# Attention and feed-forward on eight cores: where TensorE's filler products stand in the first unit, and on how many rows

## The chip, the cores and the metric

One Trainium2 chip, all 8 of its NeuronCores. Each core works on one of the eight sequences alone; nothing is exchanged. The time is device microseconds of the slowest core. The cores form two dies (0 to 3 and 4 to 7).

TensorE (PE) multiplies, PEld are its weight loads, VectorE (DVE), ScalarE (ACT) and GpSimd (POOL) work on the results, SyncE (SP) issues most DMAs. TensorE writes into eight PSUM banks. Its granted clock is shown as a share of 2.4 GHz; 0.50 is 1.2 GHz.

## What is computed

A transformer layer with the norms behind the additions, on an input of 8 sequences x 512 rows x 128 features, with 16 heads of 8 features:

```python
qkv = q @ in_w.T + qkv_bias
scores = jnp.einsum('bhsd,bhtd->bhst', qh, kh) / scaling
weights = jax.nn.softmax(scores, axis=-1)
out = jnp.einsum('bhst,bhtd->bhsd', weights, vh)
x = _layernorm(x + out @ out_w.T + out_b)
h = jax.nn.silu(x @ wg.T) * (x @ wu.T)      # 384 hidden features, weights int / 127
x = _layernorm(x + h @ wd.T)
```

## The kernel before

A core's 512 rows are cut into two halves of 256, its 16 heads into four groups of four; a half and a group make a unit, so there are 8 units (`UNITS`). A unit has 8 tiles (`TILES`): first scores 128 rows by 512 keys, second scores the same products turned around.

For each tile the kernel makes two kinds of score product. The *first score* (`score_a`, L294, product in L311) puts 128 rows x 512 keys of one head into one of three banks `ps_a`; VectorE takes the row maxima (`maxima`, L743, reduction in L748) and frees the bank. When a unit's maxima are there, GpSimd splits them into two bf16 parts (`split_maxima`, L933), TensorE turns them (`turn_shift`, L362, product in L371), ScalarE copies them, and a DMA on SP's queue writes them as extra rows into the stack of queries (`fill_shift`, L220). The *second score* (`score_b`, L314, products in L334) then yields scores with the maximum already taken off, keys on partitions, as two products of 256 columns in a bank `ps_b`; ScalarE takes the exponential (L638). `weigh_values` (L343, products in L357) multiplies with the values, in fp32, into `ps_o`.

Each score product uses 64 of the array's 128 rows: head `j` of a group works on rows 0 to 63 if `j` is even and on 64 to 127 if it is odd (`hh` = 0 or 1). So scores alternate between the halves. First score n and second score m have `hh` = n mod 2 and m mod 2.

Order on TensorE is written out by hand. After the projections come 11 first scores ahead of everything (`LEAD`), then the main loop over steps m (L497): in step m the first scores from `scored_by(m)` up to `scored_by(m + 1)`, which are two in steps 0 to 5 (n = 11 + 2m and 12 + 2m) and one from step 6 on, then second score m. Steps 0 to 7 are the first unit. `turn_shift` of unit 1 stands in step 3 behind that step's second first score (`FIRST_SHIFT_AT`), and waits for GpSimd. In step 8 the first two groups of value products of unit 0 follow the second score, which itself waits for the DMA of unit 1's shifts.

*Fillers* are products of zeros, `warm`, whose result nobody reads. `keep_warm_in` (L257, product in L260) issues them with all 128 rows and 512 columns. Eight run at the very start, one or two follow each of the 11 first scores, and in steps 1 to 3 (`WARM_STEPS`, used in L500) one stands in front of each first score, writing to `ps_o`, which is not used before step 8. Steps 0 and 4 to 7 have none.

Of the kernel before, what the change touches and what calls it, by code (L numbers as in the profile page):

```python
# [25 lines left out]
P = 128  # L26
# [22 lines left out]
HEAD_ROWS = HD * SLOTS  # L49
# [2 lines left out]
BANKS = 3  # L52
LEAD, GROWTH = 11, 6
DIRECT = (0,)
SPREAD_AT, FILL, WARM_STEPS = 9, 1, (1, 4)
FIRST_SHIFT_AT = (3, 1)
SHIFT_AT, KEEP_SHIFT_AT, LAST_SHIFT_AT = 2, 1, 1
KEEP_AT, TURN_AT, FINISH_AT = 3, 6, 7
# [10 lines left out]
def build_program():  # L69
# [10 lines left out]
    with ExitStack() as ctx:  # L80
        def sb(name, shape, dt=F32):
            return ctx.enter_context(nc.sbuf_tensor(name, shape, dt))
# [21 lines left out]
        warm = sb("warm", [P, S], BF16)  # L104
# [26 lines left out]
        ps_o = ctx.enter_context(nc.psum_tensor("ps_o", [P, S], F32))  # L131
# [45 lines left out]
        def b_bank(m):  # L177

            if m in A_BANKS:
                return ps_a[:, A_BANKS[m], :]  # L180
            return ps_b[:, (m if m < WIDE_FROM + BANKS else m - WIDE_FROM - BANKS - len(A_BANKS)) % BANKS, :]

        def b_bank_free(m):

            if m in A_BANKS:
                return a_reduced, UNITS * TILES - BANKS + A_BANKS[m]
            return exp_done, m - BANKS + 1 - (len(A_BANKS) if WIDE_FROM + BANKS < m < WIDE_FROM + 2 * BANKS + len(A_BANKS) else 0)

        def place(u):

            return divmod(u, G)

        def head(g, j):

            return (J * g + j) // 2, j % 2

        def scored_by(m):

            return min(UNITS * TILES, LEAD + m + min(m, GROWTH))
# [54 lines left out]
        def _(pe):  # L254
            pe.wait_ge(warm_set, 1)

            def keep_warm_in(bank, count):  # L257

                for _ in range(count):
                    pe.matmul(bank, warm[:, 0:P], warm[:, :], start=True, stop=True)  # L260

            keep_warm_in(ps_a[:, 0, :], 8)
            pe.wait_ge(first_loaded, 16)
            pe.wait_ge(xT_loaded, 16)
# [9 lines left out]
            for part, ready in enumerate((k_first, k_second, k_split)):  # L274
                pe.wait_ge(ready, 2)
                for p in range(2):
                    last = pe.matmul(ps_a[:, 2 * p, :], pick[:, 1, p, part, :], k_parts[:, K_SLOT[part], :],  # L277
                                     start=(part == 0), stop=(part == PARTS - 1))
# [3 lines left out]
            for p in range(2):  # L282
                for part in range(PARTS):
                    last = pe.matmul(ps_a[:, 1, cols[p]], pick[:, 0, p, part, :],
                                     q_parts[:, Q_SLOT[part], cols[0]],
                                     start=(part == 0), stop=(part == PARTS - 1))
            last.then_inc(q_picked, 1)
            pe.wait_ge(later_loaded, 16)
            for t in range(KT):
                last = pe.matmul(ps_m[:, t * P:(t + 1) * P], xT[:, t * P:(t + 1) * P], later[:, WV:WV + P],  # L290
                                 start=True, stop=True)
            last.then_inc(v_made, 1)

            def score_a(n):  # L294

                u, a = divmod(n, TILES)
                (half, g), (t, j) = place(u), divmod(a, J)
                p, hh = head(g, j)
                rows = slice(HEAD_ROWS * hh, HEAD_ROWS * (hh + 1))
                if n < BANKS:  # L300

                    pe.wait_ge(k_stacked[p], 1)
                    pe.wait_ge(q_stacked, 1)
                elif u > 0 and t == 0 and j % 2 == 0:
                    pe.wait_ge(q_filled[half][p], 16)
                    if half == 0:
                        pe.wait_ge(k_filled[p], 16)
                if n >= BANKS:

                    pe.wait_ge(a_reduced, n - BANKS + 1)  # L310
                pe.matmul(ps_a[:, n % BANKS, :], q_stack[rows, half, g, j // 2, P * t:P * (t + 1)],  # L311
                          k_stack[rows, p, :], start=True, stop=True).then_inc(a_scored, 1)

            def score_b(m):  # L314

                u, b = divmod(m, TILES)
                (half, g), (kp, j) = place(u), divmod(b, J)
                p, hh = head(g, j)
                rows = slice(HEAD_ROWS * hh, HEAD_ROWS * (hh + 1))
                if u in DIRECT:  # L320
                    if b < 2:
                        pe.wait_ge(shift_filled[u], hh + 1)
                elif b == 0:
                    pe.wait_ge(shift_filled[u], 16)
                if m >= BANKS:

                    pe.wait_ge(*b_bank_free(m))
                else:

                    pe.wait_ge(*((k_rested, 1), (k_rested, 2), (q_rested, 1))[m])  # L330
                if u < UNITS - 1:
                    for i in range(2):
                        k0 = P * (2 * kp + i)
                        last = pe.matmul(b_bank(m)[:, HALF * i:HALF * (i + 1)], k_stack[rows, p, k0:k0 + P],  # L334
                                         q_stack[rows, half, g, j // 2, :], start=True, stop=True)
                else:
                    t = kp
                    for kt in range(KT):
                        last = pe.matmul(b_bank(m)[:, P * kt:P * (kt + 1)], k_stack[rows, p, P * kt:P * (kt + 1)],
                                         q_stack[rows, half, g, j // 2, P * t:P * (t + 1)], start=True, stop=True)  # L340
                last.then_inc(b_scored, 1)

            def weigh_values(u, kt):  # L343
                half, g = place(u)
                kp, i = divmod(kt, 2)
                if i == 0:
                    pe.wait_ge(exp_done, TILES * u + J * (kp + 1))
                if kt == 0:
                    pe.wait_ge(v_filled, g + 1)
                    if u == 0:  # L350

                        pe.wait_ge(q_rested, 2)
                    else:

                        pe.wait_ge(o_kept, u)
                for j in range(J):
                    last = pe.matmul(ps_o[OROWS * j:OROWS * (j + 1), 0:HALF], v_ones[:, g, kt, j, :],  # L357
                                     probs[:, u % 2, kp, j, HALF * i:HALF * (i + 1)], start=(kt == 0), stop=(kt == KT - 1))
                if i == 1:
                    last.then_inc(pv_done, 1)  # L360

            def turn_shift(u, free):  # L362

                pe.wait_ge(max_split, 2 * u + 2)
                pe.wait_ge(*free)
                if u in DIRECT:
                    for n in range(TILES // 2):
                        last = pe.matmul(ps_m[:, P * n:P * (n + 1)], max_spread[:, n, :], ident_bf[:, :],  # L368
                                         start=True, stop=True)
                else:  # L370
                    last = pe.matmul(ps_m[0:SHIFT_ROWS, 0:P], max_parts[:, u % 2, :, :, :]  # L371
                                     .rearrange("p h c n -> p (h c n)"), ident_bf[:, :], start=True, stop=True)
                last.then_inc(shift_turned, 1)
# [12 lines left out]
            def turn_outputs(u, free):  # L386
                pe.wait_ge(o_kept, u + 1)
                pe.wait_ge(*free)
                for t in range(NT):
                    last = pe.transpose(ps_m[:, t * P:(t + 1) * P], o_raw[:, u % 2, t * P:(t + 1) * P], ident)  # L390
                last.then_inc(o_turned, 1)
# [11 lines left out]
            def turn_rows(free):  # L403
                pe.wait_ge(o_rows_made, G)
                pe.wait_ge(*free)
                for t in range(NT):
                    last = pe.transpose(ps_m[:, t * P:(t + 1) * P], o_rows[:, 0, t, :], ident)
                last.then_inc(rows_turned, 1)
# [88 lines left out]
            for m in range(WIDE_FROM):  # L497
                u, s = divmod(m, TILES)
                for i, n in enumerate(range(scored_by(m), scored_by(m + 1))):
                    if WARM_STEPS[0] <= m < WARM_STEPS[1]:  # L500
                        keep_warm_in(ps_o[:, :], 1)
                    score_a(n)
                    if (m, i) == FIRST_SHIFT_AT:
                        turn_shift(1, (shift_filled[0], 2))
                if m == WIDE_FROM - 1:
                    for kt in (0, 1):
                        weigh_values(u, kt)
                score_b(m)
                if s == 0 and u >= 1:
                    for kt in (0, 1):  # L510
                        weigh_values(u - 1, kt)
                if s == SHIFT_AT and u >= 1:
                    turn_shift(u + 1, (shift_kept, 1) if u == 1 else (o_rows_made, u - 1))
                if s == 3 and u >= 1:
                    for kt in (2, 3):
                        weigh_values(u - 1, kt)
                if (u, s) == (G + 1, 3):
                    turn_rows((shift_kept, u + 1))
                if s == TURN_AT and u >= 1:
                    turn_outputs(u - 1, (rows_kept, 1) if u == G + 1 else (shift_kept, u + 1))  # L520
# [476 lines left out]
```

## Time and profile before

| | before |
|---|---|
| median of 3 runs | 85.85 us (85.69 to 86.2) |
| profiled execution | 85.93 us |
| its span, slowest of 8 cores | 84.3 us (81.6 to 84.3) |
| TensorE busy | 76.4 us (91%) |
| VectorE busy | 59.5 us (71%) |
| ScalarE busy | 52.4 us (62%) |
| GpSimd busy | 13.6 us (16%) |

The page shows the slowest core, core 7 here. TensorE's busy time includes fillers, and its products overlap in the pipeline, so a busy TensorE is not one at its peak. A core's times count from its own first instruction.

### The profile page before, as it was taken

The page shows a single profiled execution, that of the slowest core. Times are in us where ns is not written, and L with a number is a line of the kernel's source. Part 1 is how long each engine was busy: PE and PEld are TensorE (multiplying, and loading weights), DVE is VectorE, ACT ScalarE, POOL GpSimd, SP SyncE. Part 2 cuts the span into 40 slices and gives each one's busy share as a digit, 9 for nine tenths or more (in the row PEclk, how much of TensorE's full clock was granted, in tenths as well). Part 3 has the DMA queues.
Part 4 walks back from the last instruction along what each step waited for, and adds up shares of the span by engine and source line. Part 5 has one row for each costly group of instructions (what it writes and reads, how often), then busy time and mean ns, then how long its engine had stood idle before and what let it go on. Part 6 is the DMA issues. An engine that isn't in the chain of part 4 may idle for free.

```text
span 84.3 us, 2363 instructions; the slowest of 8 cores (81.6 to 84.3 us)
## 1 busy us (share of the span) xinstructions
PE 76.4 (91%) x665; PEld 40.4 (48%) x665; DVE 59.5 (71%) x138; ACT 52.4 (62%) x109; POOL 13.6 (16%) x44
## 2 busy tenths in 40 slices
PE   2999799999997999999999999999999899989920
PEld 1356362333333334444444544455555766889910
DVE  3204969997999928989989899875654236644670
ACT  2407676508237719969789699687969692213830
POOL 5500003950010100100100101001060000333300
PEclk9999999999999569999999999999999999999995
DMA  0899527875001200201103000000000000000022
GB/s 0 209 197 281 185 39 118 165 125 113 4 8 23 45 0 2 62 8 27 37 0 64 8 2 0 4 14 0 6 0 8 0 0 0 0 8 0 0 62 62
DMA packets 4455, 3.97 MB, mean 47 GB/s; under 512 B 604, under 2 KB 3932, under 8 KB 4444
## 3 DMA queue, kind: packets, MB, share of 16 engines
q1 hardware_dynamic: 4300, 3.57, 18.9%
q10 hardware_dynamic: 144, 0.26, 1.2%
q8 instruction: 6, 0.10, 0.5%
q14 instruction: 5, 0.04, 0.2%
HBM read 1.84 MB, written 0.26 MB: 25 GB/s over the span
## 4 chain that ended last, share of the span: by engine, by line
PE 78%; DVE 9%; issue 6%; ACT 3%; DVEq 0%; ACTq 0%
PE ps_o L357 17%; PE ps_a L311 16%; PE ps_b L334 8%; DVE neg_max L748 6%; PE ps_a L260 4%; PE ps_b L260 4%; PE ps_m L390 3%; PE ps_o L381 3%; PE ps_b L267 2%; ACT probs L638 2%; PE ps_a L479 2%; PE ps_b L453 2%; PE ps_a L277 1%; PE ps_b L443 1%; PE ps_o L468 1%
## 5 line engine op out<-in xcount | busy, mean ns | idle before, releaser
L748 DVE TENSOR_REDUCE neg_max<-ps_a 128x1 f32<-128x512 f32 x64 | 40.4, 681 | 5.1 <-PE ps_a L311 4.6
L638 ACT ACTIVATE probs<-ps_b 128x512 f32<-128x512 f32 x62 | 33.6, 599 | 8.9 <-PE ps_b L334 6.8
L311 PE MATMUL ps_a<-k_stack,q_stack 64*128 64x512 bf16 x64 | 22.0, 389 | 1.1 <-DVE neg_max L748 0.3
L334 PE MATMUL ps_b<-q_stack,k_stack 64*128 64x256 bf16 x108 | 18.1, 277 | 0.0
L357 PE MATMUL ps_o<-probs,v_ones 128*32 128x256 f32 x224 | 15.9, 402 | 0.0
L311 PEld LDWEIGHTS ps_a<-k_stack,q_stack 64*128 64x128 bf16 x64 | 5.9, 94 | 13.5 <-issue 12.6
L357 PEld LDWEIGHTS ps_o<-probs,v_ones 128*32 128x32 f32 x224 | 6.4, 112 | 5.4 <-issue 3.3
L334 PEld LDWEIGHTS ps_b<-q_stack,k_stack 64*128 64x128 bf16 x108 | 6.2, 95 | 2.7 <-issue 1.3
L942 POOL CAST max_parts<-neg_max 128x8 bf16<-128x8 f32 x7 | 1.3, 189 | 36.1 <-DVE neg_max L748 36.1
L260 PE MATMUL ps_a<-warm 128*128 128x512 bf16 x8 | 3.6, 625 | 1.6 <-DVE warm L704 1.6
L260 PE MATMUL ps_b<-warm 128*128 128x512 bf16 x12 | 4.5, 389 | 0.0
L716 DVE SCALAR_TENSOR_TENSOR k_rest<-ps_b,first,k_parts 128x256 f32<-128x256 f32 x2 | 1.0, 484 | 4.8 <-ACT k_parts L598 4.8
L949 POOL TENSOR_TENSOR var_eps<-mean_var,eps 128x1 f32<-128x1 f32 x6 | 1.1, 190 | 15.6 <-DVE mean_var L790 15.6
L952 POOL TENSOR_TENSOR rstd<-var_eps,minus_half 128x1 f32<-128x1 f32 x6 | 3.3, 551 | 0.9
L598 ACT ACTIVATE k_parts<-ps_b,first 128x256 bf16<-128x256 f32 x2 | 1.0, 476 | 3.7 <-PE ps_b L267 3.7
L645 ACT CAST q_stack<-ps_m 2x512 bf16<-2x512 f32 x2 | 1.2, 576 | 3.2 <-PE ps_m L368 3.2
L390 PE MATMUL ps_m<-later,o_raw 128*128 128x128 f32 x14 | 3.0, 296 | 0.1
L652 ACT CAST shift_parts<-ps_m 16x128 bf16<-16x128 f32 x6 | 1.4, 241 | 2.3 <-PE ps_m L371 2.3
L666 ACT ACTIVATE silu<-ps_b 128x256 f32<-128x256 f32 x2 | 0.8, 385 | 3.0 <-PE ps_b L446 3.0
L260 PEld LDWEIGHTS ps_a<-warm 128*128 128x128 bf16 x8 | 1.0, 136 | 3.2 <-issue 3.2
L381 PE MATMUL ps_o<-probs,v_ones 128*32 128x128 f32 x64 | 2.2, 275 | 0.3 <-ACT probs L638 0.3
L915 POOL TENSOR_TENSOR q_parts<-q_rest,q_parts 128x256 bf16<-128x256 f32 x1 | 0.7, 669 | 10.8 <-ACT q_parts L602 10.8
(134 smaller groups left out, 101.2 us busy)
## 6 DMA issues: line engine op xcount, KB each, us to landing
q_stack<-q_parts SPq DMA_DIRECT2D x14, 64.0 KB, 2.3
k_stack<-k_parts SPq DMA_DIRECT2D x6, 128.0 KB, 3.5
w_int<-ffn_in SPq DMA_DIRECT2D x1, 576.0 KB, 7.9
pick<-pick_in SPq DMA_DIRECT2D x1, 384.0 KB, 5.5
later<-later_in SPq DMA_DIRECT2D x1, 256.5 KB, 6.2
xT<-xT_in ACTq DMA_DIRECT2D x1, 256.0 KB, 3.9
x_rows<-rows_in SPq DMA_DIRECT2D x1, 192.0 KB, 8.0
first<-first_in SPq DMA_DIRECT2D x1, 129.5 KB, 3.7
```

The lines of the kernel that those rows point to most:

```text
L260: pe.matmul(bank, warm[:, 0:P], warm[:, :], start=True, stop=True)
L267: pe.matmul(ps_b[:, n, 0:HALF], first[:, WK:WK + P], xT[:, cols[n]], start=True, stop=True).then_inc(k_made, 1)
L311: pe.matmul(ps_a[:, n % BANKS, :], q_stack[rows, half, g, j // 2, P * t:P * (t + 1)], k_stack[rows, p, :], start=True, stop=True).then_inc ...
L334: last = pe.matmul(b_bank(m)[:, HALF * i:HALF * (i + 1)], k_stack[rows, p, k0:k0 + P], q_stack[rows, half, g, j // 2, :], start=True, stop ...
L357: last = pe.matmul(ps_o[OROWS * j:OROWS * (j + 1), 0:HALF], v_ones[:, g, kt, j, :], probs[:, u % 2, kp, j, HALF * i:HALF * (i + 1)], start ...
L381: last = pe.matmul(ps_o[OROWS * j:OROWS * (j + 1), 0:P], v_ones[:, g, kt, j, :], probs[:, (UNITS - 1) % 2, t, j, P * kt:P * (kt + 1)], sta ...
L390: last = pe.transpose(ps_m[:, t * P:(t + 1) * P], o_raw[:, u % 2, t * P:(t + 1) * P], ident)
L453: pe.matmul(gate_banks[t][:, P * c:P * (c + 1)], w_ffn[:, 0, c * P:(c + 1) * P], x1T[:, 1, P * t:P * (t + 1)], start=True, stop=True).then ...
L479: last = pe.matmul(y2[1][t], last_hidden[:, t, c * P:(c + 1) * P], w_ffn[:, 2, c * P:(c + 1) * P], start=False, stop=(c == C - 1))
L638: act.activation(probs[:, u % 2, kp, j, :], b_bank(m), ACT.Exp, scale=SCORE_SCALE).then_inc(exp_done, 1)
L748: dve.tensor_reduce(neg_max[:, u % 2, j % 2, at:at + 1], ps_a[:, n % BANKS, :], AX.X, ALU.max, negate=True).then_inc(a_reduced, 1)
L952: pool.tensor_tensor(rstd[:, half, t:t + 1], var_eps[:, half, t:t + 1], minus_half[:, 0:1], ALU.pow).then_inc(ready, 1)
```

## The change

`WARM_STEPS` goes from (1, 4) to (0, 8): steps 0 to 7. The fillers in front of first scores go away (six full-row products in all). In each of the eight steps two fillers follow the second score instead. They use rows 64 to 127 alone, with the same 512 columns, the same zeros and the same bank `ps_o`; the new function takes the half as an argument, always 1 here. Nothing waits for them and they wait for nothing themselves. The fillers at the start and in the lead stay as they are.

```diff
-SPREAD_AT, FILL, WARM_STEPS = 9, 1, (1, 4)
+SPREAD_AT, FILL, WARM_STEPS = 9, 1, (0, 8)
...
+            def keep_rows_warm_in(bank, hh):
+
+                rows = slice(HEAD_ROWS * hh, HEAD_ROWS * (hh + 1))
+                pe.matmul(bank, warm[rows, 0:P], warm[rows, :], start=True, stop=True)
+
...
             for m in range(WIDE_FROM):
                 u, s = divmod(m, TILES)
                 for i, n in enumerate(range(scored_by(m), scored_by(m + 1))):
-                    if WARM_STEPS[0] <= m < WARM_STEPS[1]:
-                        keep_warm_in(ps_o[:, :], 1)
                     score_a(n)
...
                 score_b(m)
+                if WARM_STEPS[0] <= m < WARM_STEPS[1]:
+                    for _ in range(2):
+                        keep_rows_warm_in(ps_o[:, :], 1)
```

## Rows read from the trace of the kernel before

**Rows 1.** Page, part 2: busy tenths in 40 slices, TensorE and its granted clock.

```profile
PE   2999799999997999999999999999999899989920
...
PEclk9999999999999569999999999999999999999995
```

**Rows 2.** List of cores: span, mean granted clock; one core of each sort and pair.

```profile
core 1: 82.0 us, clock 0.992
core 2: 84.0 us, clock 0.968
core 3: 82.0 us, clock 0.988
...
core 7: 84.3 us, clock 0.968
```

**Rows 3.** Busy us by stretch, core 7: PE, PEld, DVE, ACT, POOL, then PEclk, DMA, GB/s.

```profile
20.50:24.50 4.00, 4.00 (x18) 1.30 (x18) 3.93 (x8) 1.09 (x2) 0.39 (x2) 1.00 0.04 10
24.50:27.80 3.30, 2.65 (x18) 1.19 (x17) 3.30 (x7) 2.58 (x6) 0.00 (x0) 0.99 0.12 26
27.80:31.20 3.40, 3.40 (x25) 1.22 (x25) 1.64 (x3) 1.39 (x3) 0.39 (x2) 0.50 0.08 17
31.20:33.00 1.80, 1.80 (x26) 0.77 (x25) 1.80 (x3) 1.70 (x4) 0.00 (x0) 1.00 0.00 0
```

**Rows 4.** The same view, core 1, the same places of the program.

```profile
23.50:26.80 3.30, 2.67 (x17) 1.18 (x17) 3.30 (x7) 2.55 (x6) 0.00 (x0) 1.00 0.12 25
26.80:30.20 3.40, 3.37 (x45) 1.63 (x45) 2.89 (x6) 2.60 (x7) 0.39 (x2) 1.00 0.08 17
```

**Rows 5.** Timeline (start, length, engine, line, operation): first second score, cores 1, 2, 3, 7.

```profile
18.96 0.38 PE L334 MATMUL ps_b<-q_stack,k_stack 64*128 64x256 bf16 x2
...
19.63 0.38 PE L334 MATMUL ps_b<-q_stack,k_stack 64*128 64x256 bf16 x2
...
18.94 0.38 PE L334 MATMUL ps_b<-q_stack,k_stack 64*128 64x256 bf16 x2
...
19.92 0.38 PE L334 MATMUL ps_b<-q_stack,k_stack 64*128 64x256 bf16 x2
```

**Rows 6.** Timeline: VectorE's maxima, two lines of core 7, then core 1.

```profile
19.43 10.00 DVE L748 TENSOR_REDUCE neg_max<-ps_a 128x1 f32<-128x512 f32 x16 [0.51 <-PE ps_a L311]
...
31.20 1.89 DVE L748 TENSOR_REDUCE neg_max<-ps_a 128x1 f32<-128x512 f32 x3 [1.76 <-PE ps_a L311]
...
28.98 3.31 DVE L748 TENSOR_REDUCE neg_max<-ps_a 128x1 f32<-128x512 f32 x5 [0.51 <-PE ps_a L311]
```

**Rows 7.** Timeline, core 7, step 1: filler, first score, filler.

```profile
20.23 0.39 PE L260 MATMUL ps_o<-warm 128*128 128x512 bf16 x1
...
20.55 0.39 PE L311 MATMUL ps_a<-k_stack,q_stack 64*128 64x512 bf16 x1
...
20.87 0.39 PE L260 MATMUL ps_o<-warm 128*128 128x512 bf16 x1
```

**Rows 8.** Timeline, core 7, bare part: first and second scores; below, one 256-column product.

```profile
26.00 0.37 PE L311 MATMUL ps_a<-k_stack,q_stack 64*128 64x512 bf16 x1 [0.32 <-DVE neg_max L748]
...
26.12 0.38 PE L334 MATMUL ps_b<-q_stack,k_stack 64*128 64x256 bf16 x2
...
26.60 0.37 PE L311 MATMUL ps_a<-k_stack,q_stack 64*128 64x512 bf16 x1
...
33.17 0.27 PE L334 MATMUL ps_b<-q_stack,k_stack 64*128 64x256 bf16 x1
```

**Rows 9.** Timeline, core 7, step 3: GpSimd's split, turn, second score, next first scores.

```profile
23.63 0.20 POOL L944 TENSOR_TENSOR max_parts<-neg_max,max_parts 128x8 bf16<-128x8 f32 x1
...
24.30 0.22 PE L371 MATMUL ps_m<-ident_bf,max_parts 128*16 128x128 bf16 x1
...
24.45 0.39 PE L334 MATMUL ps_b<-q_stack,k_stack 64*128 64x256 bf16 x2
...
24.67 0.39 PE L311 MATMUL ps_a<-k_stack,q_stack 64*128 64x512 bf16 x2
```

**Rows 10.** Timeline, value products behind step 8: core 7 with its first score, core 1.

```profile
27.79 0.58 PE L311 MATMUL ps_a<-k_stack,q_stack 64*128 64x512 bf16 x1
...
28.63 1.93 PE L357 MATMUL ps_o<-probs,v_ones 128*32 128x256 f32 x16
...
27.49 1.07 PE L357 MATMUL ps_o<-probs,v_ones 128*32 128x256 f32 x16
```

## The prediction

> **What bounds the kernel now.** I read four views in this order. First the 40 slices of the page [rows 1]: TensorE is busy almost everywhere, so its share alone says nothing; but the clock line has a hole in two slices near the middle. Next the list of cores [rows 2]: the time is that of the slowest core, and the cores fall into two sorts. Cores 0, 2, 5 and 7 take 84.0 to 84.3 us at a mean clock near 0.97, the other four 81.6 to 82.0 us at 0.99 (one line for each sort of pair stands there; 0 and 5 read like 7, 4 and 6 like 1). Third, the busy times by stretch on a core of either sort. Core 7 [rows 3] runs at 1.00 up to about 27.8 us, at 0.50 (1.2 GHz) from there to about 31.2 us, then at 1.00 (2.4 GHz). Core 1 [rows 4] is at 1.00 in the same stretch of the program. Ahead of the fall core 7 ran the bare part of the first unit: steps 4 to 7, which have no fillers, with TensorE busy 2.65 of 3.30 us on products of 64 rows. Core 1 ran the same bare part (2.67 of 3.30 us) and kept its clock. So the bare part is just enough on four cores and just too little on the other four; which cores they are depends on something that differs between cores.
>
> What the fall costs I work out twice. From cores: the two sorts do not reach the first second score together, because core 7 is late from the start (19.92 us against 18.96 on core 1 [rows 5]). From that product to the end core 7 takes 84.3 - 19.92 = 64.38 us and core 1 82.0 - 18.96 = 63.04, so the fall costs 1.34 us; by cores 2 and 3 it is (84.0 - 19.63) - (82.0 - 18.94) = 1.31. From the engine that is starved: VectorE's maxima wait 1.76 us behind the fall on core 7 and 0.51 us at the same place on core 1 [rows 6], which is 1.25 of it. The remaining 0.96 us between cores 7 and 1 is there before the first unit begins, and the change doesn't touch it.
>
> **The change part by part.** The profiled execution took 85.93 us, its span 84.3 us, so 1.6 us lie around the span; the median of the three runs is 85.85, 0.08 below. I sum against the profiled one and take the 0.08 off at the end.
>
> *Removed: six full-row fillers, two in each of steps 1 to 3.* On core 7 a filler, the first score and the next filler start 0.32 us apart [rows 7], so two scores take 1.29 us with their fillers, 0.64 each. In the bare part first scores start 0.60 us apart [rows 8], which is what VectorE's reduction allows. Sixteen maxima take 10.00 us there [rows 6], 0.625 each, so at most 16 x 0.025 = 0.40 us could come back if VectorE ran at 0.60 throughout.
>
> *Moved: the turn of the shifts of unit 1 in step 3.* GpSimd has its maxima split at 23.63 + 0.20 = 23.83 us on core 7, but the turn starts at 24.30, queued behind a filler and a score [rows 9]. Without the fillers it can start near 24.0, 0.3 us earlier. The copy by ScalarE and the shift's DMA that follow, and the second score of step 8 that waits for that DMA, come earlier by the same 0.3.
>
> *Added: sixteen 64-row fillers, two behind the second score in each of steps 0 to 7, all on rows 64 to 127.* No row shows one. The nearest are scores on the same rows: two 256-column products together take 0.38 us [rows 8] and one is 0.27 (the second starts 0.11 behind the first), so 512 columns occupy these rows for about 0.22 us, two fillers for 0.44. Scores on the other half run beside them: in the bare part the second score starts 0.12 us behind a first score of 0.37 us that works on the other 64 rows [rows 8]. Rows 64 to 127 then hold, in a step with two maxima, one first score (0.22), the second score in every other step (0.11 on average) and two fillers (0.44): 0.77 of the 1.20 us that VectorE needs. VectorE hides them in steps 0 to 5. Steps 6 and 7 have one maximum each, 0.60 us, and hold 0.22 + 0.44 = 0.66 on those rows: 0.06 over in each, 0.12 in all. In step 3 the fillers are queued behind the turn: 24.0 + 0.15 (turn) + 0.22 (second score) + 0.44 = 24.8 us for the next first score, against 24.67 now [rows 9], 0.13 late. That gives back what was won ahead of it. If none of this were hidden, see the third rival.
>
> Adding up without the clock: between -0.40 (all of VectorE's slack comes back) and +0.30 (0.13 + 0.12, and a little for the loads). I take 0.0: the pace won in steps 1 to 3 is lost again behind the turn, and the value products of step 8 stay where they are.
>
> A rule of the Trainium skill speaks against this part (TensorE: Matmul & The Clock Gate, Part 3, "The mechanism"): a weight load overlaps running products only when its row group differs. Both fillers are on one row group, so by it their loads would show. Here the rows disagree: the two products of a second score are on one row group with two loads, and the second starts 0.11 us behind the first. By the rule the sum would go to the third rival's time.
>
> *The clock.* Whether 64-row fillers keep it up is the one large unknown. Below lies the bare part, which lost the clock on four cores and kept it on four; above lie steps 1 to 3 with full-row fillers, where the stretch reads 1.00 [rows 3]. The new steps are the bare ones and two products more in each, and steps 1 to 3 with half the filler rows. I go with the upper end: bare is already enough on half of the cores, and every step now has more than that. The gain is then 1.31 to 1.34 us, on every one of the four cores, which the slowest core needs.
>
> Sum: 85.93 - 1.34 + 0.0 = 84.6, against the median 85.85 - 1.34 = **84.5 us**. The slowest core would still be one of those that start late.
>
> **The rivals.** *The clock falls all the same, and the fillers stay hidden.* For it: half the array may be too little, and steps 1 to 3 get thinner. Against it: the four cores that survive the bare part. Time: 85.85, between 85.5 and 86.05. A rule of the skill points this way (the same page, "Why this matters for your kernels": the clock drops when TensorE idles between bursts): by it the fall isn't a matter of thin products, and fillers would change nothing, 85.85. But the longest idle time of TensorE in the bare part is 0.32 us [rows 8] and core 7 fell; the trace is against it.
>
> *It falls, and fillers at half clock stand in front of the value products: slower.* The fall on core 7 comes at about 27.8 us, when the pair of step 7 would be running (the score of step 8 starts at 27.79 now [rows 10]). Behind the fall two fillers take 0.88 us instead of 0.44, and the next score and 16 value products, 1.93 us at the low clock against 1.07 [rows 10], queue behind them. What is left of the pair at the fall, 0.2 to 0.9 us, adds to the time: 86.05 to 86.75, some 86.4. It decides if the fall comes before that pair ends.
>
> *The fillers aren't hidden, though the clock stays.* The nearest row for a filler whose load shows is 0.32 us [rows 7]. Two take 0.64; steps 6 and 7 then hold 0.64 + 0.32 = 0.96 against 0.60, 0.36 too much in each, and step 3 is 0.2 later still: 0.9 in all. With 0.2 as the least: 84.7 to 85.4, some 85.1. Against it: rows 8 show loads hidden on the same row group.
>
> **How the numbers follow.** Forecast 0.73; falls and hidden 0.08; falls and slower 0.08; clock kept but fillers not hidden 0.11. About 0.5% (0.43 us) is what a measurement of this kernel can tell from no change. Faster means below 85.42: the forecast and nearly all of the last rival, 0.83. Within 0.5%: the hidden fall, 0.08 and a little, 0.09. Slower, above 86.28: 0.08. The range: below, 84.5 - 0.40 for VectorE's slack and 0.1 for the spread of the runs, 84.0; above, it takes in the third rival, 85.4, and leaves out the two falls.
>
> **What would show it.** The list of cores should have all eight near 0.99, and spans that differ only by the late start: 82.0 for the early ones, about 83.0 for core 7's sort. The stretch behind step 8 should read 1.00 on every core, and VectorE's wait there some 0.5 us on all. The turn of step 3 should come 0.3 us earlier, and scores on rows 0 to 63 should start while fillers run. I am wrong if a core still shows 0.50 in the first or second unit, or if VectorE waits longer than 0.6 us ahead of the maximum behind the first value products.

## The result: 3.4% slower, and the profile after

The changed kernel takes 88.77 us (median of 4 runs, 88.45 to 88.92) against 85.87 us of the kernel before: a ratio of 1.034, 95% interval 1.026 to 1.042. The forecast was 84.5 us, with a range of 84.0 to 85.4.

The page of the changed kernel, its part 2, answers to [rows 1]:

```profile
PEclk9999999999955556999999999999999999999995
```

The hole in the clock is wider and lies earlier: it opens at slice 12 instead of 14, and is five slices wide instead of two. The list of cores shows who has it; [rows 2] answers to it:

```profile
core 0: 81.8 us, clock 0.989
core 1: 86.7 us, clock 0.930
...
core 4: 85.1 us, clock 0.949
core 5: 82.3 us, clock 0.992
...
core 7: 86.9 us, clock 0.931
```

Cores 0, 5 and, not shown, 2 end at 81.7 to 82.3 us, as those that kept their clock did before. Cores 1 and 7, and like them 3 and 6, end at 86.6 to 86.9 with a mean clock of 0.93; core 4 lies between. Which cores fall differs from execution to execution, but in each one on record some core ends at 86.9 us or more, with a mean clock of 0.93 on at least one. The busy times by stretch, core 7 first and core 0 below it (PE, PEld, DVE, ACT, POOL, then PEclk, DMA, GB/s; [rows 3] and [rows 4] answer to them):

```profile
20.00:23.60 3.60, 2.81 (x15) 1.01 (x14) 3.60 (x7) 1.11 (x2) 0.39 (x2) 1.00 0.06 13
23.60:27.30 3.70, 3.69 (x16) 1.84 (x17) 2.40 (x5) 1.82 (x4) 0.00 (x0) 0.51 0.14 29
27.30:31.20 3.90, 3.90 (x20) 1.48 (x22) 2.44 (x4) 1.79 (x3) 0.39 (x2) 0.50 0.04 10
31.20:33.90 2.70, 2.70 (x23) 0.97 (x22) 0.86 (x2) 0.74 (x2) 0.00 (x0) 0.50 0.00 0
```

```profile
22.70:26.40 3.70, 3.34 (x24) 1.93 (x25) 3.28 (x6) 2.30 (x5) 0.00 (x0) 1.00 0.13 27
26.40:30.30 3.90, 3.90 (x51) 1.83 (x48) 3.38 (x7) 3.02 (x7) 0.40 (x2) 1.00 0.06 11
```

Core 7 is at 1.00 up to 23.6 us, that is to the middle of step 3, and at 0.50 from there to 33.9: about 10.2 us at 1.2 GHz instead of 3.4, and 4.1 us earlier. Core 0 goes through the same places at 1.00. From the first second score to the end core 0 takes 81.8 - 18.60 = 63.2 us, as good as core 1 before (63.04), and core 7 takes 86.9 - 19.44 = 67.5. So the fall now costs 4.3 us where it cost 1.34, and the difference, 2.9 us, is as large as the whole loss by medians (88.77 - 85.87 = 2.90).

The timeline of core 7 through it (start, length, engine, line, operation):

```profile
19.44 0.27 PE L339 MATMUL ps_b<-q_stack,k_stack 64*128 64x256 bf16 x1
...
20.89 0.59 PE L265 MATMUL ps_o<-warm 64*128 64x512 bf16 x2
...
22.83 0.37 PE L316 MATMUL ps_a<-k_stack,q_stack 64*128 64x512 bf16 x1 [0.22 <-DVE neg_max L754]
23.15 0.20 POOL L950 TENSOR_TENSOR max_parts<-neg_max,max_parts 128x8 bf16<-128x8 f32 x1
...
23.61 0.25 PE L376 MATMUL ps_m<-ident_bf,max_parts 128*16 128x128 bf16 x1 [0.40 <-POOL max_parts L950]
...
25.47 1.06 PE L265 MATMUL ps_o<-warm 64*128 64x512 bf16 x2
...
25.78 2.57 DVE L754 TENSOR_REDUCE neg_max<-ps_a 128x1 f32<-128x512 f32 x4 [1.30 <-PE ps_a L316]
...
28.46 1.06 PE L265 MATMUL ps_o<-warm 64*128 64x512 bf16 x2
...
29.74 1.06 PE L265 MATMUL ps_o<-warm 64*128 64x512 bf16 x2
...
30.59 0.63 PE L316 MATMUL ps_a<-k_stack,q_stack 64*128 64x512 bf16 x1
...
31.15 1.93 PE L362 MATMUL ps_o<-probs,v_ones 128*32 128x256 f32 x16
```

and two lines and the first second score of core 0:

```profile
18.60 0.27 PE L339 MATMUL ps_b<-q_stack,k_stack 64*128 64x256 bf16 x1
...
27.34 1.07 PE L362 MATMUL ps_o<-probs,v_ones 128*32 128x256 f32 x16
...
28.84 1.29 DVE L754 TENSOR_REDUCE neg_max<-ps_a 128x1 f32<-128x512 f32 x2 [0.52 <-PE ps_a L316]
```

Read it in three pieces. At full clock the pair is hidden, as forecast: the two fillers at 20.89 take 0.59 us for both, so the second starts 0.22 behind the first, and VectorE does not notice. Step 3 shows what the old fillers had covered: TensorE issues its second first score at 22.83, then stands idle 0.40 us until GpSimd's split (23.15 + 0.20) lets the turn start at 23.61, and there the clock falls. From then on a pair lasts 1.06 us. In steps 6 and 7 the pairs start 29.74 - 28.46 = 1.28 us apart, where VectorE needs 0.60 a maximum, so TensorE is the bound, with work that nobody reads. VectorE waits 1.30 us in step 4 already. The value products start 31.15 - 19.44 = 11.71 us behind the first second score, on core 0 27.34 - 18.60 = 8.74: 2.97 late. The low clock then also slows them (1.93 us against 1.07) and what follows.

### The profile page after: what moved, and what is told of

Read it like the earlier page. It is cut to its first block, busy times and chain, and to the rows that moved or that the text cites. A ratio compares the mean times of both kernels' runs of the same rounds, so it can differ in the third digit from the quotient of the medians.

```text
span 86.9 us, 2383 instructions; the slowest of 8 cores (81.7 to 86.9 us)
## 1 busy us (share of the span) xinstructions
PE 78.8 (91%) x675; PEld 41.9 (48%) x675; DVE 59.7 (69%) x138; ACT 52.7 (61%) x109; POOL 13.6 (16%) x44
## 4 chain that ended last, share of the span: by engine, by line
PE 83%; DVE 5%; issue 5%; ACT 3%; POOL 0%; DVEq 0%; ACTq 0%; POOLq 0%
PE ps_a L316 17%; PE ps_o L362 16%; PE ps_b L339 10%; PE ps_o L265 4%; PE ps_a L260 4%; PE ps_b L260 4%; PE ps_m L395 3%; PE ps_o L386 2%; DVE neg_max L754 2%; PE ps_b L272 2%; ACT probs L644 2%; PE ps_a L484 2%; PE ps_b L458 2%; PE ps_a L282 1%; PE ps_m L376 1%
## 5 line engine op out<-in xcount | busy, mean ns | idle before, releaser
L644 ACT ACTIVATE probs<-ps_b 128x512 f32<-128x512 f32 x62 | 33.8, 600 | 11.7 <-PE ps_b L339 10.0
L316 PE MATMUL ps_a<-k_stack,q_stack 64*128 64x512 bf16 x64 | 23.0, 413 | 0.8 <-DVE neg_max L754 0.4
L339 PE MATMUL ps_b<-q_stack,k_stack 64*128 64x256 bf16 x108 | 18.9, 291 | 0.0
L265 PE MATMUL ps_o<-warm 64*128 64x512 bf16 x16 | 7.1, 537 | 0.0
L265 PEld LDWEIGHTS ps_o<-warm 64*128 64x128 bf16 x16 | 1.9, 128 | 1.3 <-issue 0.8
```

What stands on the lines that cost most here:

```text
L265: pe.matmul(bank, warm[rows, 0:P], warm[rows, :], start=True, stop=True)
L644: act.activation(probs[:, u % 2, kp, j, :], b_bank(m), ACT.Exp, scale=SCORE_SCALE).then_inc(exp_done, 1)
```

## The experiments

Two theories on why the clock fell earlier. *Rows*: the six fillers of steps 1 to 3 were the same number of columns on all 128 rows, and half of the rows is too little there. *Place*: they stood in front of first scores, and without them TensorE is idle in front of the turn and behind VectorE. A second question is what the loss consists of: the fall itself, or the pairs that run behind it.

**All rows, at the new place.** The changed kernel with the old kind of filler:

```diff
-                        keep_rows_warm_in(ps_o[:, :], 1)
+                        keep_warm_in(ps_o[:, :], 1)
```

> The fillers of the changed kernel, at the same place and in the same number (two behind the second score of steps 0 to 7), on all 128 rows. Theory 'rows': half-row products let the clock fall early (23.7 us on core 7 of the changed kernel); with full rows all cores keep 1.00 through the first unit. The switches between 64 and 128 rows then cost some 0.3 to 0.5 us in steps 6 and 7, which have one maximum each: 84.6 to 85.4 us. Theory 'place': taking the fillers away from in front of the first scores leaves TensorE idle in steps 1 to 3 (0.40 us ahead of the turn of step 3 on core 7), and that let the clock fall; then it falls near 23.5 us here too, full-row fillers run at 1.2 GHz, and the time is 88 us or more.

85.39 us, ratio 0.994 (0.991 to 0.997). The list of cores, one of the highest and the lowest:

```profile
core 4: 82.6 us, clock 1.000
core 5: 83.7 us, clock 0.989
```

All eight read 0.988 or more, in the profiled run and in the seven others; nothing fell in the first unit. TensorE is idle for 0.40 us in front of the turn of step 3 here too, so that by itself does not lose the clock. The switches between products of 64 and of 128 rows put the time at the upper end of what was expected. The timeline of core 0, the pair behind step 5 and the first scores of steps 6 to 8:

```profile
26.76 0.60 PE L260 MATMUL ps_o<-warm 128*128 128x512 bf16 x2
...
27.30 0.39 PE L316 MATMUL ps_a<-k_stack,q_stack 64*128 64x512 bf16 x1
...
28.16 0.39 PE L316 MATMUL ps_a<-k_stack,q_stack 64*128 64x512 bf16 x1
...
29.02 0.39 PE L316 MATMUL ps_a<-k_stack,q_stack 64*128 64x512 bf16 x1
```

First scores are 0.86 us apart instead of 0.60 (by the start of the value products, 29.34 - 19.81 = 9.53 us behind the first second score, the whole unit is 1.0 us later than in the fastest version below). The next score starts 0.54 us behind the start of a pair, where 0.44 would be two products of 0.22: the switch from 128 to 64 rows costs 0.10. The Trainium skill has the rule (TensorEngine Tiling (Array Packing), Key Properties: a change of tiling mode drains the engine); the trace agrees.

**Half the rows, at the old place, nothing else.** The kernel before with the new function in place of the old one:

```diff
...
                     if WARM_STEPS[0] <= m < WARM_STEPS[1]:
-                        keep_warm_in(ps_o[:, :], 1)
+                        keep_rows_warm_in(ps_o[:, :], 1)
```

> The kernel before with its six fillers of steps 1 to 3 at their old place (one in front of each first score) on rows 64 to 127 alone; no others. 'Rows': the clock falls early, near 23.5 us, on the cores that start late; steps 4 to 7 are bare, so it costs less than in the changed kernel: 86.3 to 88 us. 'Place': the fillers stand where they stood, the clock falls where it fell before, near 27.8 us: 85.9 us, within 0.3.

85.95 us, ratio 1.001 (0.998 to 1.003). By the time 'place' would be right, but the list of cores speaks for 'rows' (the highest and the lowest):

```profile
core 4: 83.3 us, clock 0.980
...
core 7: 84.4 us, clock 0.949
```

All eight cores have lost the clock (none above 0.980; before, four stood at 0.99 [rows 2]), though no filler has moved, and core 7 loses it at about 24.5 us instead of 27.8. What I had not expected is that it costs so little. With bare steps behind the fall 1.2 GHz is nearly enough: the value products of core 7 start 8.64 us behind its first second score, before 28.63 - 19.92 = 8.71 [rows 5, 10]. Part of that will be a gain ahead of the fall, where half rows need no switches; at full clock it is worth 0.2 us (8.31 us on core 1 of the fourth cell of the table below, 27.49 - 19.18, against 8.53 with full rows in front).

**No fillers in the main loop.**

```diff
-SPREAD_AT, FILL, WARM_STEPS = 9, 1, (1, 4)
+SPREAD_AT, FILL, WARM_STEPS = 9, 1, (0, 0)
```

> No fillers in the main loop at all. Both theories expect an early fall, near 23.5 us on cores that start late. It parts the price of the fall from the price of the fillers that run at low clock behind it: if the sixteen half-row products behind the fall cost nothing, the time is that of the changed kernel, 88.8 us; if they are what TensorE is bound by at 1.2 GHz, 86.3 to 87.5 us, and the low clock lasts shorter than the 10.2 us of core 7 in the changed kernel.

85.93 us, ratio 1.001 (0.997 to 1.004): as fast as the kernel before. Two of the list of cores, then core 2 by stretch and its first second score:

```profile
core 2: 84.1 us, clock 0.935
core 3: 83.9 us, clock 0.932
```

```profile
21.90:25.60 3.70, 2.90 (x13) 1.12 (x13) 3.23 (x6) 1.76 (x4) 0.39 (x2) 0.51 0.03 8
25.60:29.50 3.90, 3.90 (x28) 1.26 (x29) 2.77 (x5) 2.28 (x4) 0.40 (x2) 0.50 0.17 34
```

```profile
18.60 0.38 PE L334 MATMUL ps_b<-q_stack,k_stack 64*128 64x256 bf16 x2
```

Every core falls, core 2 at about 21.9 us, and its clock stays low as long as in the changed kernel (10.2 us on four cores, 0.93 in the mean; 6.8 us on the other four, 0.96). By the median such a low clock costs no more than the short one of the kernel before. But the median hides a part of its price: the four cores with the long low clock are the four that start earliest, core 2 with its first second score at 18.60 us, where core 7 of the changed kernel has it at 19.44. From there to the end core 2 takes 84.1 - 18.60 = 65.5 us, and cores that keep their clock 63.0 in the kernel before and 63.2 in the changed one. So a long low clock without fillers costs some 2.3 us, more than the 1.34 of the short one, but not the 4.3 of the changed kernel. The expected 86.3 to 87.5 was still too high.

**Pairs in steps 0 to 3 alone.**

```diff
-SPREAD_AT, FILL, WARM_STEPS = 9, 1, (0, 8)
+SPREAD_AT, FILL, WARM_STEPS = 9, 1, (0, 4)
```

> The changed kernel with its half-row pairs in steps 0 to 3 alone; steps 4 to 7 are bare. Everything ahead of the fall is the changed kernel's. Theory 'fillers behind the fall': the low clock alone costs what it costs without fillers (85.9 us with none at all), and the rest of the changed kernel's loss is the pairs of steps 4 to 7 that run at 1.2 GHz and make TensorE late; then this gives 85.8 to 86.8 us though the clock falls as early, near 23.5 us on late cores. Rival 'the early fall itself': the loss comes from falling 4 us earlier, whatever follows; then 88 us or more.

87.24 us, ratio 1.013 (1.010 to 1.017): between the two. Core 2 falls at the same place as core 7 of the changed kernel. Its line in the list of cores, and its timeline:

```profile
core 2: 85.7 us, clock 0.936
```

```profile
19.39 0.27 PE L339 MATMUL ps_b<-q_stack,k_stack 64*128 64x256 bf16 x1
...
24.16 0.63 PE L265 MATMUL ps_o<-warm 64*128 64x512 bf16 x1
...
26.58 0.58 PE L316 MATMUL ps_a<-k_stack,q_stack 64*128 64x512 bf16 x1 [0.52 <-DVE neg_max L754]
...
29.22 1.93 PE L362 MATMUL ps_o<-probs,v_ones 128*32 128x256 f32 x16
```

The pair of step 3 (its first filler at 24.16) runs behind the fall; then the steps are bare, and the first score at 26.58 is one that waits for VectorE again. The value products start 29.22 - 19.39 = 9.83 us behind the first second score, 1.88 earlier than with the pairs of steps 4 to 7. By the end 1.2 us of it are left: from its first second score core 2 takes 85.7 - 19.39 = 66.3 us, core 7 of the changed kernel 67.5. The clock comes back at about the same time on both (33.8 and 33.9 us), with more work left in the changed kernel; that this makes up the 0.7 us is argued, not measured. By medians 88.77 - 87.24 = 1.5 us are the pairs of steps 4 to 7 and 87.24 - 85.93 = 1.3 us those of steps 0 to 3, which would leave nothing for the longer low clock. Core by core, all three at 10.2 us of low clock, the loss falls into three parts instead: 67.46 - 66.31 = 1.15 us for the pairs of steps 4 to 7, 66.31 - 65.50 = 0.81 for those of steps 0 to 3, and 65.50 - 63.20 = 2.30 for the low clock itself, 0.96 more than the 1.34 of the kernel before. Together that is the 2.9. The middle cut is rough, because without fillers the low clock begins earlier in the unit.

**Old fillers, and pairs in steps 4 to 7 only.** This undoes what the change removes and keeps what it adds to the bare part.

```diff
...
                 score_b(m)
+                if 4 <= m < 8:
+                    for _ in range(2):
+                        keep_rows_warm_in(ps_o[:, :], 1)
```

> The kernel before with its six full-row fillers, and two half-row fillers behind the second score in the bare steps 4 to 7 alone. If half-row pairs are enough where the bare part lost the clock on four cores (the step of the prediction that is in doubt, without the loss in steps 1 to 3): 1.00 on all cores and 84.5 to 84.8 us. If they are too thin there as well: 0.50 from near 27.8 us on the late cores, the pair of step 7 at half clock, 86.0 to 86.8 us.

84.46 us, ratio 0.986 with a wide interval (0.969 to 1.003); so once more:

> The old six full-row fillers and half-row pairs in steps 4 to 7 once more, for an interval: 84.3 to 84.8 us, 0.98 to 0.985 of the kernel before.

84.52 us, ratio 0.983 (0.980 to 0.985). Two of the list of cores, then core 4 by stretch and three lines of its timeline:

```profile
core 4: 82.6 us, clock 0.997
...
core 6: 81.8 us, clock 0.988
```

```profile
24.20:27.50 3.30, 3.00 (x24) 1.80 (x24) 3.30 (x7) 2.46 (x6) 0.00 (x0) 1.00 0.12 24
27.50:31.00 3.50, 3.50 (x48) 1.64 (x45) 2.99 (x6) 2.70 (x7) 0.39 (x2) 1.00 0.10 18
```

```profile
19.66 0.38 PE L339 MATMUL ps_b<-q_stack,k_stack 64*128 64x256 bf16 x2
...
28.19 1.07 PE L362 MATMUL ps_o<-probs,v_ones 128*32 128x256 f32 x16
...
29.68 1.89 DVE L756 TENSOR_REDUCE neg_max<-ps_a 128x1 f32<-128x512 f32 x3 [0.51 <-PE ps_a L316]
```

In the profiled run nothing falls, late core or early. The value products start 28.19 - 19.66 = 8.53 us behind the first second score, as on core 1 before (27.49 - 18.96 = 8.53 [rows 5, 10]), and VectorE waits 0.51 us behind them: eight half-row fillers cost nothing at full clock. This is what the prediction forecast for the whole change, and it is faster than either kernel.

**Rows and place, each alone.** Full rows in steps 1 to 3 but behind the second score, half-row pairs in steps 4 to 7:

```diff
-SPREAD_AT, FILL, WARM_STEPS = 9, 1, (0, 8)
+SPREAD_AT, FILL, WARM_STEPS = 9, 1, (1, 8)
...
-                        keep_rows_warm_in(ps_o[:, :], 1)
+                        if m < 4:
+                            keep_warm_in(ps_o[:, :], 1)
+                        else:
+                            keep_rows_warm_in(ps_o[:, :], 1)
```

> Fillers in pairs behind the second score, as in the changed kernel, but on all rows in steps 1 to 3, on half the rows in steps 4 to 7, none in step 0. It parts rows from place in steps 1 to 3. If the rows of the fillers in steps 1 to 3 are what kept the clock: 1.00 through the first unit on all cores, 84.4 to 84.9 us, as with the old fillers plus pairs. If their place in front of the first scores is: the clock falls near 23.5 us on late cores, 87.5 us or more.

84.79 us, ratio 0.987 (0.984 to 0.989); a late core by stretch:

```profile
20.20:24.20 4.00, 3.33 (x17) 1.19 (x16) 4.00 (x8) 1.18 (x3) 0.39 (x2) 1.00 0.04 9
24.20:27.50 3.30, 3.00 (x21) 1.37 (x21) 2.67 (x5) 2.27 (x5) 0.00 (x0) 1.00 0.16 34
```

And half rows in steps 1 to 3 in front of the first scores, pairs in steps 4 to 7 (the version with old fillers and pairs, its old fillers replaced one for one by `keep_rows_warm_in`):

> The fourth of the table rows x place: half-row fillers in steps 1 to 3 at the old place, in front of first scores, and half-row pairs in steps 4 to 7. Theory 'rows': the clock falls near 23.5 us on late cores and the pairs behind it run at 1.2 GHz, 87 us or more, though no filler has moved. Theory 'place': the clock stays at 1.00 and the time is 84.4 to 84.9 us, as with full rows in front.

87.89 us (87.81 to 88.10, five runs) beside 85.94 of the kernel before. Two of the list of cores, then core 4 by stretch:

```profile
core 1: 82.0 us, clock 0.993
...
core 4: 86.2 us, clock 0.933
```

```profile
20.00:23.30 3.30, 3.07 (x15) 1.02 (x13) 3.30 (x7) 1.04 (x2) 0.39 (x2) 1.00 0.06 13
23.30:27.00 3.70, 3.46 (x18) 1.91 (x19) 3.24 (x6) 2.20 (x5) 0.00 (x0) 0.53 0.10 20
27.00:30.00 3.00, 3.00 (x13) 1.09 (x10) 1.82 (x3) 1.36 (x3) 0.39 (x2) 0.50 0.11 23
```

With this the table is full. Fillers in steps 1 to 3, pairs in steps 4 to 7 in all four (the changed kernel, bottom right, has a pair in step 0 as well; all rows in its place kept the clock in the first experiment):

| | in front of first scores | behind the second score |
|---|---|---|
| all rows | 84.52, no fall | 84.79, no fall |
| half the rows | 87.89, falls | 88.77, falls |

Whether any core falls, rows decide and place does not. Nor does TensorE's busy time in steps 1 to 3 part them: all rows behind the second score keep it busy 3.33 of 4.00 us and the clock stays, half rows in front 3.07 of 3.30 and it falls. Whether place has a part in how many cores fall isn't shown: with half rows in front two of eight fell in the profiled run (0 and 4) and three to five in the others, with half rows behind five, and two to six in the others. The time is that of the slowest core, so one is enough.

**How much the bare part needs.** The old fillers in steps 1 to 7:

```diff
-SPREAD_AT, FILL, WARM_STEPS = 9, 1, (1, 4)
+SPREAD_AT, FILL, WARM_STEPS = 9, 1, (1, 8)
```

> The kernel before with its full-row fillers in front of first scores in steps 1 to 7 instead of 1 to 3. The clock stays at 1.00 on all cores; each full-row filler switches the array between 64 and 128 rows, 0.32 us from start to start, so steps 6 and 7 need 0.86 us against 0.60, some 0.5 us late in all: 84.8 to 85.3 us, slower than with half-row pairs in steps 4 to 7 (84.46).

85.24 us, ratio 0.991 (0.989 to 0.994), all cores at 0.99 or more: the clock is kept, and the full-row fillers take back half of the gain. The value products of core 7 start 29.25 - 19.94 = 9.31 us behind its first second score, against 8.53 with the pairs. That the loss would lie in steps 6 and 7, at 0.86 us each, was wrong: first scores start 0.64 to 0.65 us apart there. And the old fillers with a single half-row filler in each of steps 4 to 7:

> The old six full-row fillers and one half-row filler instead of two behind the second score in steps 4 to 7. Full rows ahead keep the clock until step 4; if one half-row product a step is enough from there on, 84.3 to 84.7 us on all cores at 1.00; if it is too little, the clock falls near 27.8 us on late cores as in the kernel before, with one product at half clock ahead of the value products: 85.8 to 86.4 us.

84.58 us, ratio 0.988 (0.983 to 0.992), all cores at 0.993 or more in the profiled run. One is enough where full rows stand ahead of it.

## Why the prediction was wrong

**What bounds the kernel** held: the fall of the clock in the first unit is worth 1.3 us, and a kernel without it takes 84.5 us, which is what the old fillers plus pairs take.

**The sum without the clock** held. Forecast were 0.0 us, between -0.40 and +0.30. Core 0 of the changed kernel, which keeps its clock, needs 63.2 us from its first second score, core 1 before 63.04: 0.1 to 0.2. The turn of step 3 starts 23.61 - 19.44 = 4.17 us behind the first second score, before 24.30 - 19.92 = 4.38: earlier, though 0.21 rather than 0.3. The third rival, fillers whose loads show, fell with it: the second filler of a pair starts 0.22 us behind the first. Its price, 0.32 us from a filler to a score [rows 7], was that of a switch between 128 and 64 rows. The rule of the Trainium skill that a load overlaps running products only when its row group differs (TensorE: Matmul & The Clock Gate, Part 3, "The mechanism") does not hold in these traces: both fillers of the pair have a load of their own, on one row group.

**The step that failed** is this one: "I go with the upper end: bare is already enough on half of the cores, and every step now has more than that." The first half is wrong. Bare was not enough by itself on half of the cores. Those cores lived on the full-row fillers ahead: with half rows at the same place all eight fell, and with none all eight fell too. The second half is true to the letter, since every step has more than a bare one, and it did not help: steps 0 to 3 had their pairs, and on core 7 the clock fell in step 3, at 23.6 us. What these steps had lost, half the rows of the fillers in steps 1 to 3, I had written down beside it and not weighed. What I took for a lower bound of the new kernel was a mixture of full-row fillers and bare steps, and the change takes part of that mixture away.

**The slower rival** had the mechanism, fillers at half clock in front of the value products, and 0.08 for it. Its size was off, 86.05 to 86.75 against 88.77, because it kept the fall at 27.8 us, where only the pair of step 7 is left. The fall came at 23.6, so the pairs of steps 3 to 7 ran behind it, core by core 1.2 us for steps 4 to 7 and some 0.8 for those of steps 0 to 3, of which on core 7 only step 3's ran behind it (no kernel parts that step from the others). The low clock also lasted 10.2 us instead of 3.4, which is the other 1.0. My sum had 0.77 of 1.20 us filled on rows 64 to 127 at full clock; at half clock the same step holds 1.54. A row for it was there: the same kind of score took 0.37 us at 2.4 GHz [rows 8] and 0.58 at 1.2 [rows 10].

What stays open: why some cores pass a stretch at full clock and others fall in it, and why it stays low longer on some than on others. That late starters fall more often is seen in both kernels (in the changed one the three that kept their clock have three of the four earliest first second scores), but without fillers it is the four earliest that fall first and stay low longest, and nothing here changes a core's start alone. Nor was it tried to give step 3 alone its old fillers back, or to put half-row fillers on rows 0 to 63.

## What to carry to other kernels

A filler that holds the clock has two prices: what it takes at full clock, and what it takes once the clock has fallen in spite of it. Work out the second as well, because weak fillers that fail are worse than none (88.8 us against 85.9 here). When a change swaps one kind of filler for another, compare stretch by stretch what each stretch loses, and don't take a stretch that survives on some cores as safe: it may live on its neighbour. The cheap form, products on as many rows as the work beside them, is good behind full-row fillers that have held the clock, as steps 4 to 7 show.

## What the runs showed that I had not expected

No fillers at all is as fast as the kernel before (85.93 us and 85.97 in the same set of runs), although the clock is at 1.2 GHz for 7 to 10 us on every core. Two things make up for it: VectorE's 0.60 us per maximum hides most of the slower products in the bare part (the value products of core 2 start 27.56 - 18.60 = 8.96 us behind the first second score, 0.43 later than at full clock), and the cores with the longest low clock start earliest.

At the low clock the half-row fillers keep TensorE occupied (3.90 of 3.90 us on core 7 from 27.3 to 31.2) without the clock coming back; it came back on core 7 only after the fp32 value products had run. That is not so everywhere. Core 0 with half rows in front fell at about 24.1 us and had its clock back at about 27.5, with nothing but products of 64 rows in between and 1.5 us ahead of its value products at 29.00:

```profile
23.90:27.40 3.50, 3.50 (x19) 1.93 (x19) 3.17 (x6) 2.41 (x5) 0.00 (x0) 0.53 0.13 26
27.40:29.00 1.60, 1.60 (x12) 0.60 (x9) 1.31 (x3) 0.78 (x2) 0.19 (x1) 0.96 0.16 32
```
